# First layer-norm deviations one batch further ahead of the routing scatters, and two instead of three cleared tiles per expert

### What does this kernel compute?

```python
# _L0_xattn_ref: 8 heads, q and k normalised, softmax, values (q = layernorm(x), k = v = ctx)
x = x + tanh(g_xattn[0]) * _L0_xattn_ref(_layernorm(x), ctx_2048, ctx_2048)
x = x + tanh(g_ffn[0]) * _L0_ffn_ref(_layernorm(x), ...)

def _moe_block(x2d, ...):                 # T = 1024 tokens, E = 32, TOP_K = 6, F = 176
    scores = jax.nn.softmax(x2d @ wg_router.T, axis=-1)
    topk_w, topk_idx = jax.lax.top_k(scores, TOP_K)
    topk_w = topk_w / (jnp.sum(topk_w, axis=-1, keepdims=True) + 1e-20)
    ...
    C = CAP_FACTOR * (T * TOP_K // E)     # 384 slots per expert
    xe = jnp.zeros((E, C, D), x2d.dtype).at[flat_idx, safe_pos].add(x_rep)
    g = jnp.einsum('ecd,edf->ecf', xe, w_gate)
    u = jnp.einsum('ecd,edf->ecf', xe, w_up)
    ye = jnp.einsum('ecf,efd->ecd', jax.nn.silu(g) * u, w_down)
    y_tok = ye[flat_idx, safe_pos] * vmask
    y = jnp.sum(y_tok.reshape(T, TOP_K, D) * topk_w[..., None], axis=1)
    sh = jax.nn.silu(x2d @ ws_gate) * (x2d @ ws_up) @ ws_down
    return y + sh
```

### Which lines change?

`rstd` of batch 3 moves ahead of the loops (with its statistics on VectorE), and in each iteration the statistics and `rstd` are those of batch `t + 4` instead of `t + 3`. Slots 256 to 383 of each expert are no longer cleared: `FILLS` falls from 6 to 4, with transfers of the same size. The optional third tile now masks its rows on VectorE by the expert's token count; one small VectorE operation keeps the counts.

```diff
-TCAP = CAP // P
-FILLS = 6
+FILLS = 2 * TILES
+        counts = sb("counts", [P, E])
+        live_bits, dead = sb("live_bits", [P, 1], I32), sb("dead", [P, 1])
...
             def clear_slots(i):
-                n, (e0, t) = E * TCAP // FILLS, (i // TCAP * (E * TCAP // FILLS), i % TCAP)
+                n, (e0, t) = E * TILES // FILLS, (i // TILES * (E * TILES // FILLS), i % TILES)
...  # TensorE, inside the If
-                    pe.wait_ge(s_x_in[0], e * 16 + (16 * (E // RING) + 16))
+                    pe.wait_ge(s_masked, e + 1)
...  # VectorE
             ln1(2)
+            ln1_stats(3)
             dve.wait_ge(s_tg, 1)
             for t in range(B + 3):
...
-                stats1(t + 3)
+                stats1(t + 4)
...
-                mean_var1(t + 3)
+                mean_var1(t + 4)
...
             dve.wait_ge(s_cnt, 1)
+            dve.tensor_scalar(counts[:, :], pos_ps, -1.0, None, ALU.mult).then_inc(s_cnts, 1)
...  # VectorE, inside the If
+                dve.wait_ge(s_cnts, 1)
                 with dve.Fori(0, E) as e:
+                    dve.wait_ge(s_x_in[0], e * 16 + (16 * (E // RING) + 16))
+                    dve.tensor_scalar(live_bits[:, :], counts[:, bass.ds(e, 1)], ..., ALU.is_gt, ALU.mult).then_inc(s_live, 1)
+                    dve.tensor_scalar(dead[:, :], counts[:, bass.ds(e, 1)], ..., ALU.is_le).then_inc(s_live, 1)
+                    dve.wait_ge(s_live, e * 2 + 2)
+                    rows = slot[:, 0, 0, :].bitcast(I32)
+                    dve.tensor_tensor(rows, rows, live_bits[:, :].to_broadcast([P, ROW]), ALU.bitwise_and).then_inc(s_bits, 1)
+                    dve.wait_ge(s_bits, e + 1)
+                    dve.scalar_tensor_tensor(out=slot[:, 0, 0, R_TOK:R_TOK + 1].bitcast(U32), ...).then_inc(s_masked, 1)
...  # GpSimd
             rstd(2, *ln1)
+            rstd(3, *ln1)
             for t in range(B + 3):
-                if t + 3 < B:
-                    rstd(t + 3, *ln1)
+                if t + 4 < B:
+                    rstd(t + 4, *ln1)
```

More of the change, by code:

```diff
@@ L186, in flamingo_block_kernel @@
         s_cnt, s_cmax, s_flag = sem("counts"), sem("count_max"), sem("flag")
+        s_cnts, s_live, s_bits, s_masked = sem("counts_kept"), sem("rows_live"), sem("dead_rows_cleared"), sem("rows_masked")
         s_shps, s_sg_s, s_h_s, s_hps_s, s_y_s, s_base = (
@@ L1111, in _ @@
             with dve.If(n_max > TILES * P):
+                dve.wait_ge(s_cnts, 1)
                 with dve.Fori(0, E) as e:
+                    dve.wait_ge(s_x_in[0], e * 16 + (16 * (E // RING) + 16))
+                    dve.tensor_scalar(live_bits[:, :], counts[:, bass.ds(e, 1)], cst[:, C_TOKEN + TILES:C_TOKEN + TILES + 1], -1.0,
+                                      ALU.is_gt, ALU.mult).then_inc(s_live, 1)
+                    dve.tensor_scalar(dead[:, :], counts[:, bass.ds(e, 1)], cst[:, C_TOKEN + TILES:C_TOKEN + TILES + 1], None,
+                                      ALU.is_le).then_inc(s_live, 1)
+                    dve.wait_ge(s_live, e * 2 + 2)
+                    rows = slot[:, 0, 0, :].bitcast(I32)
+                    dve.tensor_tensor(rows, rows, live_bits[:, :].to_broadcast([P, ROW]), ALU.bitwise_and).then_inc(s_bits, 1)
+                    dve.wait_ge(s_bits, e + 1)
+                    dve.scalar_tensor_tensor(out=slot[:, 0, 0, R_TOK:R_TOK + 1].bitcast(U32),
+                                             in0=empty[:, R_TOK:R_TOK + 1].bitcast(U32), scalar=dead[:, :],
+                                             in1=slot[:, 0, 0, R_TOK:R_TOK + 1].bitcast(U32),
+                                             op0=ALU.mult, op1=ALU.add).then_inc(s_masked, 1)
                     dve.wait_ge(s_xps, e + (E + 1))
```

### What did one profiled run look like?

One profiled execution on the slowest core, in us unless ns is written; L12 is line 12 of the kernel. 1 busy time (PEld: TensorE's weight loads), 2 busy tenths in 40 slices (PEclk: granted clock), 3 DMA queues, 4 the chain that ended last, 5 costly groups with the idle time before them and its releaser, 6 DMA issues.

```text
span 300.8 us, 6620 instructions
## 1 busy us (share of the span) xinstructions
PE 240.0 (80%) x2084; PEld 200.5 (67%) x2084; DVE 206.8 (69%) x600; ACT 169.9 (56%) x367; POOL 168.3 (56%) x146
## 2 busy tenths in 40 slices
PE   0577999904998977998999999999999999994000
PEld 0143455502554667987999999999999999993000
DVE  2343377406456677566999999999999999994006
ACT  4375788803767365335766767676766767651000
POOL 3244032077776777400475687666867778888800
PEclk9985999985999999999999999999999999998555
DMA  6899999983333599690599999999999996556685
GB/s 191 256 394 393 374 357 358 354 307 117 121 122 112 183 328 338 211 323 27 148 253 267 278 265 259 264 264 261 270 263 266 275 232 73 60 65 70 72 230 203
DMA packets 65361, 69.21 MB, mean 230 GB/s; under 512 B 4656, under 2 KB 63664, under 8 KB 65328
## 3 DMA queue, kind: packets, MB, share of 16 engines
q1 hardware_dynamic: 53520, 52.54, 54.7%
q0 software_dynamic: 11520, 16.26, 28.2%
q10 hardware_dynamic: 288, 0.00, 0.0%
HBM read 33.40 MB, written 35.39 MB: 229 GB/s over the span
## 4 chain that ended last, share of the span: by engine, by line
PE 39%; DMA 16%; SPq 12%; POOL 11%; issue 10%; DVE 6%; ACT 4%; POOLq 1%; DVEq 0%; ACTq 0%
PE score_ps L387 16%; PE bank L387 11%; SPq L250 9%; POOL acc L1186 9%; DMA acc<-probs,tok_a 9%; DMA slot_rows<-empty 7%; PE score_ps L473 3%; PE score_ps L337 3%; PE bank L518 2%; PE bank L355 2%; ACT probs L616 2%; POOL slot_rows L1159 2%; SPq L240 1%; SPq L239 1%; PE bank L395 1%
## 5 line engine op out<-in xcount | busy, mean ns | idle before, releaser
L1186 POOL DMA_INDIRECT acc<-probs,tok_a x64 | 104.4, 1632 | 56.7 <-DVE tok_a L1083 25.0
L387 PE MATMUL score_ps<-parts_a 128*128 128x352 f32 x256 | 74.2, 333 | 0.4 <-issue 0.4
L1159 POOL DMA_INDIRECT slot_rows<-zrow,dest x48 | 47.5, 990 | 26.9 <-issue 24.5
L387 PE MATMUL bank<-parts_a,parts_b 88*128 88x256 f32 x384 | 61.2, 296 | 1.1 <-DVE parts_b L1061 1.0
L387 PEld LDWEIGHTS bank<-parts_a,parts_b 88*128 88x128 f32 x384 | 49.7, 191 | 1.6 <-issue 1.5
L387 PEld LDWEIGHTS score_ps<-parts_a 128*128 128x128 f32 x256 | 46.6, 188 | 0.6 <-issue 0.6
L387 PE MATMUL score_ps<-parts_a,parts_b 128*128 128x352 f32 x128 | 41.1, 321 | 0.0
L724 ACT ACTIVATE probs<-score_ps 128x176 f32<-128x176 f32 x64 | 20.3, 318 | 33.3 <-PE score_ps L387 33.3
L616 ACT ACTIVATE probs<-score_ps 128x2048 f32<-128x2048 f32 x16 | 30.0, 1877 | 12.8 <-PE score_ps L337 12.3
L1022 DVE TENSOR_TENSOR parts_a<-arena,parts_a 128x704 fp32r<-128x704 f32 x32 | 28.5, 891 | 4.5 <-ACT parts_a L704 0.8
L1076 DVE TENSOR_SCALAR probs<-bank,xs 128x256 f32<-128x256 f32 x64 | 30.3, 474 | 1.0 <-issue 0.6
(11 more groups left out here) (114 smaller groups left out, 378.4 us busy)
## 6 DMA issues: line engine op xcount, KB each, us to landing
slot_rows<-empty SPq DMA_DIRECT2D x6, 2560.0 KB, 20.1
xs<-slot_rows SPq DMA_DIRECT2D x32, 320.0 KB, 4.7
arena<-in_L_ffn_w_gate_dram SPq DMA_DIRECT2D x32, 176.0 KB
arena<-in_L_ffn_w_up_dram SPq DMA_DIRECT2D x32, 176.0 KB
arena<-in_L_ffn_w_down_dram SPq DMA_DIRECT2D x32, 176.0 KB
acc<-zero_row SPq DMA_DIRECT2D x2, 1152.0 KB, 14.8
probs<-acc SPq DMA_DIRECT2D x8, 256.0 KB, 4.1
xs<-in_x_dram SPq DMA_DIRECT2D x8, 128.0 KB, 3.2
```

The costliest lines, as they stand in the source:

```text
L387: mm = pe.matmul(ps, x_part, w_part, start=first and i == 0, stop=last and i == 2)
L1159: pool.indirect_dma_start(out=slot_dram[:, :], out_offset=bass.IndirectOffsetOnAxis(ap=dest[:, b, k:k + 1], axis=0), in_=zrow[:, b, :], in ...
L1186: pool.indirect_dma_start(out=acc_dram[r % 2][:, :], out_offset=bass.IndirectOffsetOnAxis(ap=tok_a[:, e % YR, t:t + 1], axis=0), in_=ysc[: ...
```

### What were the times without the change?

| | |
|---|---|
| time, median of 3 | 301.39 us (300.23 to 306.5) |
| profiled execution's own time | 302.94 us |
| its span in the trace | 300.8 us |
| PE (TensorE) busy | 240.0 us, 80% |
| DVE (VectorE) busy | 206.8 us, 69% |
| ACT (ScalarE) busy | 169.9 us, 56% |
| POOL (GpSimd) busy | 168.3 us, 56% |

### What was expected?

The prediction took the late clearing of the slots as the bound. Removing VectorE's 11.67 us stall plus about 1 us of lost clock gave 301.4 - 12.5, about 289 us, with 285.5 to 294 us 8 times in 10.

### What happened to the run time?

Run time went down by 4.4%.

| | before | after |
|---|---|---|
| time, median | 300.81 us (299.62 to 306.5) | 287.94 us (285.24 to 291.11) |
| ratio to before | | 0.9561 (95% interval 0.9497 to 0.9625) |
| span of the profiled execution | 300.8 us | 282.8 us |
| its own time | 302.94 us | 285.24 us |

What follows compares the result with a forecast made beforehand.

Steps and rivals of the forecast that it cites:

- The end of the clears: Slot clearing: two clears fewer, at some 7.25 us each, end it near 44.9 us instead of 59.39.
- the start of the scatters: GpSimd's scatters after the clears: they can start at about 47 us instead of 59.6.
- Either alone would remove most of the 11.67 us: VectorE's wait for batch 7's deviation: fewer clears or earlier deviations each remove most of it; the two don't add up.
- The two paths: To the first expert: attention and shared expert gain 11.67 plus about 1 us; scatters and slot loads 12.6 plus about 1.
- the sum: Attention and shared expert, ending at the first expert's matmuls at 137.62, move forward by 11.67 us plus about 1 us of clock.
- The other side: Scatters beside accumulator zeroing and attention slow down, end near 127 us; time stays about 301 us (within 2%: 0.06).

### Why was the prediction right?

The prediction was 289 us, from 285.5 to 294; the kernel takes 287.94 us instead of 300.81, a ratio of 0.9561 (0.9497 to 0.9625).

**The main cause: the clearing of the slots ended too late.** Six transfers of 2560 KB landed by 59.39 us, and the first scatter waited for all of them. With four of them (and the masking of the optional third tile, which is not run) and the deviations in their old order, the kernel took 288.6 us, a ratio of 0.9609 (0.9536 to 0.9682), which the whole change's ratio can't be told from; the first expert began at 125.98 instead of 137.62. The reason is the order in GpSimd's queue: the first layer norm's deviation of batch 7 stood behind six scatters that could not start, so VectorE waited 11.67 us for it and TensorE ran dry. In the trace of before its statistics are ready at 55.33, and GpSimd comes to it at 68.16, when the sixth scatter is through. The rows of VectorE's and GpSimd's timelines:

```profile
55.15 0.18 DVE L782 BATCH_NORM_AGGREGATE mv<-st 128x2 f32<-128x6 f32 x1
```

```profile
60.50 1.23 POOL L1159 DMA_INDIRECT slot_rows<-zrow,dest  x1 [11.52 <-issue]
...
68.16 0.26 POOL L1136 TENSOR_SCALAR ve<-mv 128x1 f32<-128x1 f32 x1
```

The Trainium skill ("TensorE: Matmul & The Clock Gate", section "Architectural detail: the array is 16× 32×32, not 1× 128×128") says that GpSimd works strictly first in, first out, each of its processors (the Q7 cores) by itself; this case's trace agrees, with the 12.8 us that the deviation waited behind the scatters.

**The end of the clears was well sized, the start of the scatters by 2.35 us too early.** The prediction had the clears end near 44.9 us by taking away two times 7.25 us from 59.4; they ended by 44.5. It had the scatters start at about 47, when the last input is written; they start at 49.35, since GpSimd itself is busy until 49.02 with the deviation of batch 7 and the split of the last shared weights. This cost nothing, for the slots were loaded from 114.02, and TensorE first turns slots (transposes the first expert's rows) only at 122.02, without a wait for them.

**"Either alone would remove most of the 11.67 us" was right of the stall and wrong as a price of the time.** With the order of the deviations alone VectorE's stall was gone, but the kernel took 292.32 us, a ratio of 0.9722 (0.9657 to 0.9787): 2.8% instead of 4.4%. The scatters still began at 60.88, the slots were loaded from 124.42, and TensorE stood still for 5.07 us until they landed, then ran at half clock again (1.08 us instead of 0.63 for the same four matmuls). The first expert began at 131.20, which is 6.42 us sooner than before, against 12.72 with both parts. In the trace of before the slots were loaded from 126.96, the first of them landing after some 2.9 us, and TensorE turned them first at 134.75:

```profile
134.75 0.60 PE L473 MATMUL score_ps<-cst,xs 128*128 128x128 f32 x4
```

That path had only about 4.9 us of slack, and with the stall taken out it became the longer one. The 6.42 us are, within 0.2 us, those 4.9, and 2.54 by which the slot loads themselves came sooner, less 0.86 that TensorE lost at half clock between its first turn of slots and the first expert (3.73 us instead of 2.87).

The whole change needed the shorter clearing, and the order added nothing that the runs show. With the shorter clearing alone VectorE's wait was 0.52 us, and the first expert began at 125.98 instead of 124.90; but at 97 us that trace was 0.25 us ahead, and it fell behind where the granted clock was 0.50 from 98 to 100 us instead of 1.00.

**The two paths, moved together, gave the sum.** The prediction had 11.67 us and about 1 us of clock on TensorE's path, and about 13.6 us on the path over the scatters; the first expert came 12.72 us sooner and the slot loads 12.94 us. On the second path two errors offset each other: the first scatter came 11.15 us sooner instead of 12.6, and from it to the slot loads it took 1.79 us less instead of about 1. How closely 12.72 meets the sum is in part luck. A second trace of the kernel before has its first expert at 140.39, 2.77 us later than the first, with TensorE longer at half clock; against that trace the change's first expert, traced in the shortest of its four executions (285.24 us), is 15.49 us sooner. The loop over the experts did not change: from the first expert's matmuls to the last add it is 140.84 us after the change, and 140.85 us in a second trace of the kernel before. The first trace of before had 146.4 us there, which is 5.56 of the 18.0 us by which its span differs from the span after the change; the medians differ by 12.87.

**The other side did not come.** It was that the scatters, started beside the zeroing of the accumulators and the whole attention, would slow down and end near 127 us. From the first scatter to the slot loads it took 64.7 us (49.35 to 114.02), and 66.5 us before (60.50 to 126.96). A single scatter's mean went from 990 to 996 ns. The zeroing was hardly met: the DMA engines' busy share falls from 1.05 (48 to 49 us) to 0.31 (50 to 52 us) just as the scatters begin. In the kernel before the first scatters did run beside it, at a share of 1.04 from 60 to 65 us, and followed each other every 1.27 to 1.30 us after the first, as later.

The end of a scatter in the timeline is not its landing: with the new order alone the last one is shown from 121.84 for about 1 us, while the chain has its transfer until 124.35 (2.51 us). The Trainium skill ("Perfetto Trace Analysis", section "DMA Instruction — SWDGE (GPSIMD)") says that the window of such an instruction ends with the making of the descriptors and not with the movement of the data; this trace agrees, with the 1.5 us between.

### What carries over to other kernels?

When an early engine waits because a small operation stands behind a blocked one in some queue, ask first what blocks the head of that queue: here the shorter clearing was worth 3.9% by itself, the reordering of the queue 2.8% by itself and, with the shorter clearing in place, nothing that the times show. Before pricing the removal of a stall, find the next path into the same point and its slack: 11.67 us of stall were worth 6.42 us as long as the slots came late. And do not price a change from one pair of traces: two traces of the same kernel put the first expert at 137.62 and 140.39 us, and the last add 146.4 and 140.85 us behind it. What was lost before a stage and what was lost in it is told apart only by reading both at the stage's end, and by tracing the same kernel again.

### What did the runs show of the hardware?

After the two longest stalls here TensorE came back at half of its clock (1.2 of 2.4 GHz, a granted clock of 0.50), and how long that lasted differed between executions of one kernel. In both traces of the kernel before it had waited 11.3 us. In one the stretch from 75 to 80 us then had a clock of 1.00, in the other 0.69. With the new order of the deviations alone, after TensorE had stood still for 5.07 us, the granted clock is 0.50 from 125 to 131.2 us.

Half clock also came without such a stall. Where the shared expert's matmuls stand between shorter waits, the granted clock was 0.50 from 98 to 100 us with the shorter clearing alone and with the new order alone, and 0.57 from 112 to 116 in the second trace of the kernel before. In the same places it was 1.00 with the whole change and in the first trace of the kernel before. TensorE's longest wait just ahead was 1.03 to 1.27 us in the three and 1.04 and 1.05 us in the two. Twelve matmuls of 2.16 us took 3.15 with the shorter clearing alone. Why the clock fell in three of the five traces is not shown.

VectorE's normalisation of batch 5, which takes 0.40 us for batch 6, took 1.27 us where it began beside a two-input subtraction on GpSimd, in all five traces. Lines of the change's trace, from the two engines' timelines:

```profile
40.38 1.27 POOL L1168 TENSOR_TENSOR wsd_r<-wsd,wsd_r 128x512 fp32r<-128x512 f32 x1
```

```profile
40.53 1.27 DVE L794 TENSOR_SCALAR arena<-xs,mv,rstd 128x256 f32<-128x256 f32 x1
49.18 0.40 DVE L794 TENSOR_SCALAR arena<-xs,mv,rstd 128x256 f32<-128x256 f32 x1
```

The two end within 0.15 us of each other (41.65 and 41.80). That the one holds up the other is a reading of these lines; no run took the subtraction away.
